# Stage heads reordered in a twelve-sublayer decoder kernel

## The edit

- `Start`: five small tables come on ACT's queue behind the weights; three others, late, behind x; the first projections wait for the weights only.
- `head_attention` without rotation: keys first, a bank of PSUM for each projection, two groups ahead of the scores and two among them. The output bias is added by POOL in four parts. In the last attention POOL also squares the context for the alignment.
- The bias table is a class, `BiasTables`, and is built during the clustered attention: split on POOL, 128 matmuls and four copies in late turns of the loop, its parts on POOL after the loop. The block ahead of the biased attention is gone.
- Clustered attention: the one-hot of the keys is made on POOL ahead of the norm.
- Decaying attention: sums ahead of the first key projection. Wide attention: first keys ahead of the norm's transposes, taken by ACT. Balanced experts: the first balancing round stands behind one unit's projections, not two.
- Alignment: the distance is summed with factors of -1/2 and clipped with a factor of -2, the gates are in 16 bits, and the path's comparisons are on DVE in two steps a group.

The diff, cut:

```diff
         self.x, self.context, self.ident, self.headmask = A["x"], A["ctx_1024"], A["c_ident"], A["c_headmask"]
-        self.weights, self.tables = weights, [(m.headmask[:], self.headmask)] + tables
...
             batches = slice(self.PER * g, self.PER * g + self.PER)
             sp.dma_start(m.X[:, batches, :], self.x[batches].rearrange("b s d -> s b d")).then_inc(m.x_in[g], 16)
-        for dst, src in self.tables:
-            sp.dma_start(dst, src).then_inc(m.tables_in, 16)
...
     def scalar(self, act):
         for dst, src in self.weights:
             act.dma_start(dst, src).then_inc(self.m.weights_in, 16)
+        for dst, src in self.tables:
+            act.dma_start(dst, src).then_inc(self.m.tables_in, 16)
...
-            self.loaded(pe)
+            pe.wait_ge(m.weights_in, 16 * len(self.weights))
...
-        biased = m.named("scaled")
+        biased = m.named("scaled", GROUPS)
         if first:
             opening = Start(m, ctx, A, loads[:len(W)], loads[len(W):], (5, 7, 5, 3))
         else:
-            opening = Opening(m, ctx, (1, 3, 5, 7), where is not None)
+            opening = Opening(m, ctx, (0, 1, 2, 3))
+        own_bank = {("k", 0): 4, ("q", 0): 5, ("v", 0): 6, ("k", 1): 7, ("q", 1): 4, ("v", 1): 5,
+                    ("k", 2): 6, ("q", 2): 7, ("v", 2): 4, ("k", 3): 6, ("q", 3): 7, ("v", 3): 6}
+        emptied = {("q", 1): ("k", 0), ("v", 1): ("q", 0), ("k", 2): ("v", 0), ("q", 2): ("k", 1), ("v", 2): ("q", 1),
+                   ("k", 3): ("k", 2), ("q", 3): ("q", 2), ("v", 3): ("k", 3)}
...
+                def project(g, names):
+                    opening.ready(pe, g)
+                    for n in names:
+                        if (n, g) in emptied:
+                            before, at = emptied[n, g]
+                            pe.wait_ge(taken[before].sem, taken[before].at(0, at))
+                        bank = own_bank[n, g]
+                        if n == "v":
+                            for j in range(G):
+                                last = mm(m.PS[:, bank, j * 128:(j + 1) * 128], src[:, G * g + j, :], W["v"][:],
+                                          start=True, stop=True)
+                        else:
+                            x512 = (m.XT if n == "q" else src)[:, G * g:G * g + G, :].rearrange("p a c -> p (a c)")
+                            last = mm(m.PS[:, bank, :], W[n][:], x512, start=True, stop=True)
+                        last.then_inc(made[n].sem, 1)
+                if rope:
+                    opening.turn(pe, (0, 1))
+                else:
+                    opening.turn(pe, (0, 1))
+                    project(0, "kqv")
+                    opening.turn(pe, (2, 3))
+                    project(1, "kqv")
+                    opening.ready(pe, 3)
...
+                    if b < 2 and not rope:
+                        project(b + 2, "kq" if b else "kqv")
...
+                    if b == 1 and not rope:
+                        project(3, "v")
...
-                    if b == 2:
-                        pool.tensor_tensor(m.X[:], m.X[:], bo[:].unsqueeze(1).to_broadcast([128, NB, D]),
+                    if 2 <= b < 2 + GROUPS:
+                        part = m.X[:, G * (b - 2):G * (b - 2) + G, :]
+                        pool.tensor_tensor(part, part, bo[:].unsqueeze(1).to_broadcast([128, G, D]),
                                            ALU.add).then_inc(biased.sem, 1)
+                    if squares and G <= b < G + GROUPS:
+                        part = slice(G * (b - G), G * (b - G) + G)
+                        pool.tensor_tensor(m.context_squares[:, part, :], m.CT[:, part, :], m.CT[:, part, :],
+                                           ALU.mult).then_inc(m.context_squared, 1)
...
+                def take_keys(g):
+                    act.wait_ge(made["k"].sem, made["k"].at(0, g))
+                    act.activation(KT[:, G * g:G * g + G, :].rearrange("p a c -> p (a c)"), m.PS[:, own_bank["k", g], :],
+                                   ACT.Identity, bias=bcol[:, 1:2]).then_inc(taken["k"].sem, 1)
+                if not rope:
+                    take_keys(0)
+                    opening.move(act, (2, 3))
+                    take_keys(1)
+                for g in range(GROUPS if rope else 0):
                     if 1 <= g < GROUPS - 1:
...
+                if causal and not rope:
+                    dve.tensor_copy(tiles[:], tiles_f[:])
+                def take(g, n):
+                    batches = slice(G * g, G * g + G)
+                    bank = own_bank[n, g]
+                    dve.wait_ge(made[n].sem, made[n].at(0, g))
+                    if n == "q":
+                        ins = dve.tensor_scalar(QT[:, batches, :], m.PS[:, bank, :].rearrange("p (a c) -> p a c", a=G),
+                                                bcol[:, 0:1], None, ALU.add)
+                    else:
+                        ins = dve.tensor_tensor(V[:, batches, :], m.PS[:, bank, :].rearrange("p (a c) -> p a c", a=G),
+                                                bv[:].unsqueeze(1).to_broadcast([128, G, 128]), ALU.add)
+                    ins.then_inc(taken[n].sem, 1)
+                if not rope:
+                    for g in range(2):
+                        take(g, "q")
...
                 dve.drain()
                 for b in range(NB + 3):
+                    if b == 2 and not rope:
+                        take(GROUPS - 1, "v")
                     if b < NB:
                         maxima(b)
-                    if b == 3:
-                        dve.wait_ge(biased.sem, biased.at(0))
+                    if b < 2 and not rope:
+                        take(b + 2, "q")
+                        if b == 0:
+                            take(2, "v")
+                    if 3 <= b < 3 + NB and (b - 3) % G == 0:
+                        dve.wait_ge(biased.sem, biased.at(0, (b - 3) // G))
...
-            if b + 1 < NB:
+            if 0 < b + 1 < NB:
...
+                def first_keys(i):
+                    for j in range(H):
+                        c = H * i + j
+                        last = mm(m.PS[:, 6 + i, j * S:(j + 1) * S], W["k"][:, c * 128:(c + 1) * 128], src[:, 0, :],
+                                  start=True, stop=True)
+                    last.then_inc(first_made.sem, 1)
                 def project(n, b, i):
                     wait_spare(n, b, i)
+                    if n == "q" and b == 0:
+                        pe.wait_ge(first_taken.sem, first_taken.at(0, i))
                     if n == "v":
...
-                opening.turn(pe, range(4))
+                opening.loaded(pe)
+                first_keys(0)
+                first_keys(1)
+                opening.turn(pe, (0, 1))
                 opening.ready(pe, 0)
                 for b in range(-1, NB + 1):
+                    if b == 0:
+                        opening.turn(pe, (2, 3))
                     if 0 <= b < NB:
                         score(b, 0)
                         score(b, 1)
...
+class BiasTables:
...
+    def start(self, due):
+        self.due = due
+        self.table_split, self.made, self.moved = (self.m.named("table_split"), self.m.named("rel_quarter", self.PARTS),
+                                                   self.m.named("rel_moved", self.PARTS))
...
+        pool.tensor_copy(self.stacked[64:96], self.split[64:96, 2]).then_inc(self.table_split.sem, 1)
+        pool.drain()
+        pool.tensor_scalar(self.fill16[:], self.mask8[:], -1.0, self.FILL, ALU.add, ALU.mult)
+    def tensor(self, pe, i, bank):
+        if i:
+            pe.wait_ge(self.moved.sem, self.moved.at(0, i - 1))
+        else:
+            pe.wait_ge(self.table_split.sem, self.table_split.at(0))
+        n = S // self.PARTS
+        for k in range(n):
+            last = self.m.nc.tensor.matmul(self.m.PS[:, bank, k * NH:(k + 1) * NH],
+                                           self.bucket16[:, S - 1 - (n * i + k):2 * S - 1 - (n * i + k)], self.stacked[:],
+                                           start=True, stop=True)
+        last.then_inc(self.made.sem, 1)
...
+    def scalar(self, act, i, bank):
+        n = S // self.PARTS
+        act.wait_ge(self.made.sem, self.made.at(0, i))
+        act.copy(self.rel[:, :, n * i:n * i + n].rearrange("p h k -> p k h"),
+                 self.m.PS[:, bank, :].rearrange("p (k h) -> p k h", h=NH)).then_inc(self.moved.sem, 1)
...
+    def gpsimd_parts(self, pool):
+        upper, parts, rest = self.rel[:, NH // 2:NH, :], self.parts, self.rest
+        pool.wait_ge(self.moved.sem, self.moved.at(0, self.PARTS - 1))
+        pool.tensor_copy(parts[:, 0], upper)
...
+                    if FREE <= b < FREE + 2 * behind.PARTS and (b - FREE) % 2 == 0:
+                        if b == FREE:
+                            pe.wait_ge(g_moved.sem, g_moved.at(0, NB - 1))
+                        behind.tensor(pe, (b - FREE) // 2, G)
...
+                pool.wait_ge(m.ahead, opening.due)
```

(93 more changed lines are left out.)

233 lines of the change are left out of this document (99 added, 134 removed).

## The computation

```python
x = _layernorm(x + _L0_attn_ref(x, ...))            # causal attention, rotary
...                                                  # linear attention; quantised ffn
x = _layernorm(x + _L1_attn_ref(x, ...))            # clustered attention
x = _layernorm(x + _L1_xattn_ref(ctx_1024, x, ...)) # attention with bias
    bias = rel_bias[:, rp_bucket]
    scores = jnp.where(mask, scores + bias[None], -1000000000.0)
...                                                  # golden experts
x = _layernorm(x + _L2_attn_ref(x, ...))            # decaying attention
    cum = jnp.cumsum(log_alpha, axis=1).transpose(0, 2, 1)
    decay = jnp.exp(jnp.where(causal, cum[:, :, :, None] - cum[:, :, None, :], -jnp.inf))
x = _layernorm(x + _L2_xattn_ref(x, ctx_1024, ...)) # wide attention, heads of 64
x = _layernorm(x + _L2_ffn_ref(x, ...))             # experts, routed by 20 balancing rounds
    la = la - logsumexp(la, axis=-1); la = la - logsumexp(la, axis=-2)
x = _layernorm(x + _L3_attn_ref(x, ...))            # causal attention
x = _layernorm(x + _L3_xattn_ref(ctx_1024, x))      # time-warp alignment
    D = sqrt(maximum(aa + bb - 2.0 * ab, 0.0)); r = d_ij + min(min(up, left), diag)
    expanded = zeros.at[j_idx].add(small[i_idx] * valid)   # along the path traced back
...                                                  # gelu ffn
```

## Where the time went without the edit

| | |
|---|---|
| median of 3 runs | 1896.1 us (1893.52 to 1896.41) |
| profiled execution, time | 1898.34 us |
| profiled execution, span | 1896.2 us |
| PE / PE weight loads / DVE / ACT / POOL busy | 81% / 59% / 61% / 45% / 23% |
| mean granted PE clock | 0.886 of full speed |
| norm's root (L213): linear, quantised, clustered, biased | at 149.6, 190.0, 229.4, 332.6 us |
| golden, decaying, wide, balanced experts | at 486.1, 591.1, 895.6, 1128.2 us |
| causal without rotation, alignment, gelu, end | at 1498.0, 1624.8, 1850.7, 1888.8 us |

### Its profile

One profiled execution on the slowest core, in us unless ns is written; L12 is line 12 of the kernel. 1 busy time (PEld: TensorE's weight loads), 2 busy tenths in 40 slices (PEclk: granted clock), 3 DMA queues, 4 the chain that ended last, 5 costly groups with the idle time before them and its releaser, 6 DMA issues. The chain is left out here.

```text
span 1896.2 us, 35241 instructions
## 1 busy us (share of the span) xinstructions
PE 1534.0 (81%) x13387; PEld 1113.5 (59%) x13407; DVE 1159.1 (61%) x2865; ACT 844.1 (45%) x2039; POOL 429.3 (23%) x500
## 2 busy tenths in 40 slices
PE   6898388699898999995999988999999889553016
PEld 3666254466556777774888864666666557442014
DVE  3887846588585455554666646634443479576663
ACT  2885234399423655552555544522222278232003
POOL 3442324432001244444222220000000143200022
PEclk9998579799897999997999998999999989755558
DMA  3000100100201000001200000000000000322100
GB/s 81 2 3 4 30 0 1 35 2 2 67 1 45 2 2 1 2 2 42 94 2 1 2 21 1 1 0 1 1 1 0 25 2 3 55 36 35 36 9 23
DMA packets 45929, 31.78 MB, mean 17 GB/s; under 512 B 22512, under 2 KB 41793, under 8 KB 45249
## 3 DMA queue, kind: packets, MB, share of 16 engines
q1 hardware_dynamic: 44897, 29.14, 6.3%
q10 hardware_dynamic: 864, 0.39, 0.1%
HBM read 25.32 MB, written 4.19 MB: 16 GB/s over the span
## 5 line engine op out<-in xcount | busy, mean ns | idle before, releaser
L1913 ACT ACTIVATE sub_act_g<-psum 128x512 f32<-128x512 f32 x160 | 95.1, 597 | 294.2 <-PE psum L1873 294.1
L1938 DVE TENSOR_TENSOR sub_hid<-sub_act_g,psum 128x512 f32<-128x512 f32 x160 | 109.7, 686 | 172.9 <-ACT sub_act_g L1913 171.9
L1883 PEld LDWEIGHTS psum<-sub_experts_d,sub_hid 128*128 128x128 f32 x1280 | 165.5, 191 | 77.0 <-issue 61.7
L1883 PE MATMUL psum<-sub_experts_d,sub_hid 128*128 128x128 f32 x1280 | 170.7, 277 | 7.0 <-DVE sub_hid L1938 6.8
L1872 PE MATMUL psum<-all_XT,sub_experts_g 128*128 128x512 f32 x320 | 168.4, 608 | 2.0 <-DVE sub_hid L1938 2.0
L185 POOL TENSOR_SCALAR all_X<-all_X,sub_norm_st 128x128 f32<-128x128 f32 x44 | 37.1, 853 | 582.2 <-DVE sub_norm_st L169 571.5
L1873 PE MATMUL psum<-all_XT,sub_experts_u 128*128 128x512 f32 x320 | 166.1, 601 | 0.0
L616 ACT ACTIVATE sub_P<-psum,sub_less 128x128 f32<-128x128 f32 x384 | 104.8, 391 | 18.0 <-DVE sub_less L685 18.0
L492 PE MATMUL psum<-all_ident,sub_P 128*128 128x128 f32 x768 | 106.6, 283 | 7.2 <-ACT sub_PT L604 3.6
L1873 PEld LDWEIGHTS psum<-all_XT,sub_experts_u 128*128 128x128 f32 x320 | 62.0, 194 | 78.7 <-issue 78.7
L492 PEld LDWEIGHTS psum<-all_ident,sub_P 128*128 128x128 f32 x768 | 85.8, 143 | 27.8 <-issue 24.9
(11 more groups left out here) (490 smaller groups left out, 3646.6 us busy)
## 6 DMA issues: line engine op xcount, KB each, us to landing
sub_experts_g<-in_f_g SPq DMA_DIRECT2D x1, 2048.0 KB
sub_experts_u<-in_f_u SPq DMA_DIRECT2D x1, 2048.0 KB
sub_experts_d<-in_f_d SPq DMA_DIRECT2D x1, 2048.0 KB
all_X<-in_x SPq DMA_DIRECT2D x4, 256.0 KB, 4.5
dist_scratch<-sub_dist SPq DMA_DIRECT2D x4, 256.0 KB, 2.3
sub_gates<-gate_scratch SPq DMA_DIRECT2D x8, 128.0 KB, 2.7
out_x<-all_X SPq DMA_DIRECT2D x4, 256.0 KB
costs_scratch<-sub_cost_rows SPq DMA_DIRECT2D x29, 32.0 KB, 1.9
```

Of the source, the lines that this page charges most:

```text
L1883: last = mm(m.PS[:, 4 + e % 2, j * 128:(j + 1) * 128], hid[:, e % 2, c, j * 128:(j + 1) * 128], wd[:, chunks * e + c, :], start=(c == 0), ...
L1913: act.activation(act_g[:, n % 2, :], m.PS[:, 2 * (n % 2), :], ACT.Silu).then_inc(silued.sem, 1)
L1938: dve.tensor_tensor(hid[:, e % 2, u % chunks, :], act_g[:, n % 2, :], m.PS[:, 2 * (n % 2) + 1, :], ALU.mult).then_inc(freed.sem, 1)
```

## On the chip

New time over old: 0.9741, so faster.

The changed kernel takes 1849.0 us in the median of four runs (1846.65 to 1849.78); the kernel before took 1896.26 beside it (1893.52 to 1897.8). The ratio is 0.9741, with an interval of 0.972 to 0.9763: 47 us less. The profiled execution took 1849.06 us, with a span of 1847.0 us and a mean granted PE clock of 0.894 (0.886 before).

The account below looks back on a forecast made before the run. Waits between engines behind each sublayer's norm were taken to bound the kernel where the change acts. The terms summed to 40 us, 36 kept because new POOL work in two loops can hold DVE up: likeliest 1860 us, range 1846 to 1876.

Parts of the forecast that it names:

- biased attention: table moved, two projection groups of four ahead of the scores: Norm's root to first score pass, 27.8 us before: about 13 us less, 2.5 back as DVE copies in the loop, leaving 10.5.
- causal attention without rotation: Its way from the norm's root to the first score pass, 17.7 us before, gets 3.5 us shorter.
- Late projections come back as time in the loop: Biased attention's loop: of about 13 us saved ahead of the scores, 2.5 come back as DVE copies inside the loop.
- The strongest way to a slower kernel: Projections among the scores keep PE at its lower clock and POOL's additions stretch the loops: 1905 us; slower overall 0.03.
- Decaying sums 2.5: Decaying attention: sums start right after their input, 608.7 instead of 613.47 us, but the key projection follows them: 2.5 us less.
- The gather behind the clustered norm 3: Clustered attention: the gather behind its norm gives 3 us less.
- Alignment 9: Alignment: path comparisons on DVE, about 1.9 us a group, take 5 us off the tail; head and one 16-bit pass 4.
- The chained steps gained nothing from 16 bits: Alignment's 127 chained steps: nothing expected from 16-bit gates.
- The other 4 us of the forecast: Alignment: 4 us less from its head and one 16-bit pass together.
- Start 5: Kernel's start: first projections wait for the weights alone, not for tables until 14.85 us; about 5 us less.
- balanced experts 3: Balancing chain's turn no longer waits for a second unit's projections until 1143.44 us, its input being ready at 1139.8: 3 us.
- wide attention 3.3: First keys of the wide attention: 3.3 us less.

## Review

### Why the prediction was right, and where it was not

Forecast were 1860 us, between 1846 and 1876; the kernel takes 1849.0 (ratio 0.9741, 0.972 to 0.9763), so the direction and the range were right, and the gain of 47 us was larger than the 36 forecast. The main cause is the one that was named: the time between the norm of a sublayer and its first full work got shorter. The largest part lies in the attention with bias, where the first scores come 12.0 us after the norm's root instead of 27.8, and the stage falls from 153.5 to 137.5 us. With the bias table put back into a block of its own that stage took 149.7 us and the kernel 1856.6; with all projections put back ahead of the scores the two attentions without rotation took 5.4 and 7.9 us more, and the kernel 1856.4.

That the time fell into the range is in part luck, as terms missed in both directions: the decaying attention gave 9.3 us more than forecast, the biased one 5.5 and the causal one without rotation 3.6, while the golden experts and the clustered attention together took 9.7 more. The start, the balanced experts, the wide attention and the head of the alignment were not put back one by one; what is said of them rests on the rows of the two kernels.

| term of the forecast | forecast, us | measured, us |
|---|---|---|
| start: wait for the weights alone | 5 | 5.2 |
| biased attention: table moved, two projection groups of four ahead of the scores | 13, of which 2.5 come back | 15.7 in the head, 0.3 in the loop |
| causal attention without rotation | 3.5 | 6.5 in the head, 0.6 in the loop |
| decaying attention: sums first | 2.5 | 11.8 |
| balanced experts: one unit ahead of the chain | 3 | 3.0 |
| wide attention: first keys beside the norm | 3.3 | 2.1 |
| clustered attention: one-hot ahead | 3 | -0.9 |
| alignment | 9 | 10.8 |
| golden experts (not forecast) | 0 | -5.8 |

**Late projections come back as time in the loop: wrong.** The forecast took the VectorE copies of the late groups as work added to the loop, 2.5 us in the attention with bias. They went into a gap. Before, TensorE (PE) stood idle for 5.04 us between the first two score passes of the causal attention without rotation, and the next pass of eight matmuls took 2.09 us instead of 1.14, at a granted clock of 0.50 (1.2 GHz). With projections in the gap the clock stays at 1.00 and the loops are 0.3 us (with bias) and 0.6 us shorter. With all projections put back in front, the same 5.04 us gap and the same 2.09 us pass were back, and the causal loop was 2.5 us longer, at a mean clock of 0.74 in its first 13 us; the loop with bias stayed as long as it was, so there the late groups took nothing and gave nothing. The strongest way to a slower kernel that the forecast gave, PE held at its lower clock by projections among the scores, is the opposite of what happened. The Trainium skill, page "TensorE: Matmul & The Clock Gate", section "HAM oscillation — how this bites in real kernels", tells of kernels whose engine idles between bursts and begins each burst at the lower clock; the two rows here, 1.14 and 2.09 us for the same matmuls, agree.

**Decaying sums 2.5: right in kind, mis-sized.** The forecast let the decay's sums start as soon as their input is ready, ahead of the first key projection, and took part of that off again for the projection behind them. With the key projection put back ahead of the sums, the stage took 4.5 us more. The forecast missed a second move in the diff: the clearing of a buffer on GpSimd stands ahead of the norm now. Put back after the norm it cost 4.8 us in this stage and gave 1.0 back in the one before. VectorE's twelve normalisations took 5.21 us instead of 3.43, TensorE waited 1.47 us in its transposes, and 32 matmuls behind them ran at 1.2 GHz, 6.88 us instead of 3.84. In all six traces with the clearing ahead of the norm these matmuls took 3.76 to 3.99 us, in both with it behind 6.87 or 6.88. The remaining 2.5 of the 11.8 us were not tested; 1.7 of them can be seen in the key projection, which took 3.78 us at a clock of 0.50 in the kernel before and 2.05 at 1.00 with only its place put back. The Trainium skill, page "SBUF — State Buffer", section "Terms", says that VectorE and GpSimd share a pair of ports which one instruction holds for its whole length. The trace agrees for the clearing: it took 1.80 us, and VectorE's row grew by 1.78.

**The gather behind the clustered norm 3: taken back.** The forecast gave 3 us for making the keys' one-hot ahead of the norm. The one-hot is early, and without the table's work the stage was 1.9 us shorter than before. But a block ends when its last engine ends. GpSimd's five passes over the table come after the loop, and VectorE's first step of the next norm waited 3.11 us for them (0.30 before). The forecast put no cost on the place where the table went; it is 2.8 us.

**Golden experts: not in the forecast.** No line of them is changed, and they took 110.8 us instead of 105.0. Of these 5.8 us, 1.0 comes from the clearing that now runs ahead of the next norm: beside it a small VectorE step, which still counts to this stage, took 1.25 us instead of 0.17, and with the clearing put back behind that norm the stage took 109.8. The rest goes with the clock. The same 32 small matmuls for the logits, 5.1 us after the root in both, took 6.83 us and 3.79, as the granted clock rose 15 us after the root or later in one and about 5 in the other; the second and third pair of the experts' matmuls behind it also took 1.91 us each instead of 1.65 and 1.02. Among the traces of the six kernels with one part put back, the row took 3.75 us in one (stage 106.0, the 105.0 from before and the 1.0 of the clearing) and 6.83 or 6.84 in five (109.8 to 111.2). The balanced experts have the same row; in the changed kernel and these six it took about 4.0 us where the stage took 366.8, and 6.8 where it took 368.5 to 370.0. What made the clock rise early in one trace and late in another was not tested.

**Alignment 9: nearly right, a term missing.** The tail was forecast at 5 less and became 5.3 less, with 1.8 to 1.9 us for a group's two comparisons on VectorE, as forecast. With one comparison put back on GpSimd the tail took 5.4 us more. The chained steps gained nothing from 16 bits, as forecast: 0.33 us for a count of 127 gates in both. But the gates are also written to memory and read back before the first step. That wait fell from 8.03 to 4.96 us, and with 32-bit gates alone it was 8.49. A reload of cost rows that the change doesn't touch held the stage up by 1.5 us more and took back as much; in the seven traces of the new kernels this wait lay anywhere between 6.62 and 8.21 us. The other 4 us of the forecast came nearly as said: 3.0 from the head, and 1.1 from the one pass of two 16-bit inputs, 1.23 us instead of 2.29. The Trainium skill, page "VectorE: DVE Perf Modes", section "The perf-mode tier table (the rule you actually need)", gives `tensor_tensor` twice the rate for 16-bit operands; this pass agrees.

**Start 5, balanced experts 3, wide attention 3.3.** The first two are as forecast (the first sublayer took 143.0 to 146.1 us in the traces with the new start, 149.6 before). In the balanced experts the turn of the column sum comes 12.3 us after the root instead of 15.3, with the logits row at 4.0 us in both; where that row took 6.8 us, the stage took 368.5 us or more, and little of the 3 us was left against the 369.9 before. The wide attention gave 2.1, as its sixteen early matmuls took 3.75 us at the lower clock and held the norm's transposes up by 0.8.

### What to carry to other kernels

- Look for the gap before pricing work that is moved into a loop: in both loops here engines that stood idle took the work at no cost, and TensorE kept its clock.
- Work moved behind another block's loop is paid if it ends after that loop: look at which engine ends the block last, and start its share earlier.
- Single stage lengths moved by 2 to 5 us with the moment of the clock's rise, with no code of theirs changed; a part worth less than that is judged from its own rows, not from the whole time.

### What was not expected of the hardware

- A 1.80 us clearing of 128x2048 on GpSimd added 1.8 us to VectorE's twelve normalisations in two traces (5.21 and 5.22 us, 3.43 without it).
- The same 32 matmuls with 8 columns took 3.75 to 4.06 us or 6.83 to 6.84 us in different traces, according to the granted clock.
- Gates of half the size, written and read back, shortened the wait for the first block of them from 8.03 us (8.49 in the run with 32 bits alone) to between 4.96 and 5.29, in six traces.
